# Expert outputs added to the result in memory by the scatters themselves, in place of two scattered halves that are loaded and summed

## The chip, the cores and the metric

One core of a Trainium2 chip runs the whole program in one launch. The engines are PE (matrix products), DVE (vector work), ACT (activations), POOL (GpSimd, which also issues the indirect DMAs) and SP (which issues plain DMAs). The metric is the device time of one execution in microseconds.

## What is computed

A cross-attention block on 2048 tokens (16 tiles of 128), and behind it a layer in which each token goes through two of eight experts, chosen by a gate. The second part is the one that matters here:

```python
x = x + xattn(layernorm(x), ctx, ...)
h = layernorm(x)
gate_logits = einsum('nsd,de->nse', h, gate_w) + gate_b
_, top_idx = top_k(gate_logits, 2)
all_out = relu(einsum('nsd,edo->nseo', h, expert_w) + expert_b)
x = x + take_along_axis(all_out, top_idx[..., None], axis=2).mean(axis=2)
```

## The kernel before

The attention is a pipeline over 64 groups (16 tiles, four groups of four heads each). `walk` calls `slot(b, k)` on every engine for the slots -4 to 69; each engine's slot does its piece of several groups and tiles in an order written out by hand, and engines wait for one another by semaphores.

The experts are computed in two ways. The last three tiles (13 to 15) are **dense**: all eight experts for each token (`dense`, 12 pieces of two experts), weighted by the gates and summed on DVE into `acc[0]` to `acc[2]`, which SP stores to `out[13]` to `out[15]`. The first 13 tiles (NS) are **gathered**. As soon as a tile's gate is known, DVE finds for each token its next free place in the regions of its two experts (`place`, `filled`, lines 1674 to 1688), and POOL scatters the token's normalized row into the region of each (`slots`, line 1378). A row has 256 values, the token's number, and one more that tells which of its two experts has the higher place. In slots 60 to 62 DVE builds a table of jobs (`count_blocks`, `experts_of_jobs`, `rows_of_jobs`, lines 1462 to 1510): a job is a block of 128 rows of one expert, and there are NJ = 33 jobs, enough for any routing. An expert's last block is moved back so that it ends with the region's last row; rows that an earlier block has done are dropped (`job_drop` puts their index out of bounds). From slot 64 on the jobs run:

- SP loads the block's rows (`wanted`, line 1735), at most eight jobs ahead (RING).
- PE turns them (`turn`), ACT and DVE split them into a high and a low part (`jx_hi`, `jx_lo`), PE multiplies with the expert's weights (`product`), with column offsets from words that it loads into registers, ACT applies the relu and the factor 0.5 (`jout`, line 1241).
- DVE computes the row's place in the result (`prepare`, lines 1512 to 1525): `is_high` chooses one of two halves, then `jidx`.
- POOL scatters `jout` to `halves` by `jidx` (lines 1410 to 1414). `halves` has two areas of 13 x 128 rows: each token's two experts write to different areas, so no two scatters touch the same row, and nothing orders them. The semaphores `put0` to `put7` tell of landings; `jout` and `jidx` of job j - 8 must have been sent before they are written again.

Jobs 0 to 10 run in slots 64 to 69 beside the end of the attention, the others behind; eight pieces of the dense tiles lie between jobs, four behind the last. `rstd2` (line 1365), part of the second layernorm of a tile, is on POOL's queue in the slots, too.

Behind the last scatter SP waits for all of them, loads both halves in four parts (SUM_PARTS, line 1743), DVE adds them to `x_all` (`add_halves`, line 1552), and SP stores `x_all` to `out` (line 1749), between the stores of `acc`.

Of the kernel before, what the change touches and what calls it, by code (L numbers as in the profile page):

```python
# [23 lines left out]
F32 = mybir.dt.float32  # L24
# [31 lines left out]
ROW = D + 2  # L56
# [3 lines left out]
FIRST_PACK = NJ - PACK * (WORDS - 1)  # L60
NOWHERE = 8192.0
# [3 lines left out]
def kernel_program(nc, x, ctx_t, ctx_near, itok, w_kvc, w_dq, w_uq_t, w_qr, w_uk_t, w_kr, w_uv_t, w_o,  # L65
                   gate_w, gate_b, expert_w, expert_b, rope, w_kvc_t, out):
    with ExitStack() as ctx:
# [7 lines left out]
        halves = nc.dram_tensor("halves", (2 * NS * P, D), F32)  # L75
# [30 lines left out]
        pack_step = sb("pack_step", [P, NJ])  # L106
# [77 lines left out]
        def gb(name, shape, dt=F32):  # L184
# [18 lines left out]
        late_mem = ExitStack()  # L203
        half = [late_mem.enter_context(nc.sbuf_tensor(f"half{i}", [P, NS, D], F32)) for i in range(2)]
        late_mem.close()
# [27 lines left out]
        is_high = [sb(f"is_high{i}", [P, 1]) for i in range(RING)]  # L233
# [5 lines left out]
        job_region, job_seen, job_drop = sb("job_region", [P, NJ]), sb("job_seen", [P, NJ]), sb("job_drop", [P, NJ])  # L239
# [29 lines left out]
                 *(f"ld_job{i}" for i in range(RING)), *(f"put{i}" for i in range(RING)), "jT_done", "jx_hi_done", "jx_lo_done", "jidx_done", "is_high_done",  # L269
                 "je_done", "jrelu_done", "half_added", "sum_stored",  # L270
                 *(f"ld_half{i}" for i in range(8))]
# [267 lines left out]
        def constants(pool):  # L539
# [13 lines left out]
            pool.wait_ge(S("pack_set"), 1)  # L553
# [72 lines left out]
        SUM_PARTS = [slice(0, 2), slice(2, 6), slice(6, 10), slice(10, NS)]  # L626
# [5 lines left out]
        def job_between(i):  # L632

            return JOBS_BETWEEN.get(i) if isinstance(i, int) else None

# [585 lines left out]
        def _(act):  # L1221
# [14 lines left out]
            def job(j):  # L1236
# [3 lines left out]
                at_least(act, f"put{j % RING}", 16 * (j // RING))  # L1240
# [95 lines left out]
        def _(pool):  # L1336
            opening_pool(pool)

            def slot(b, k):
# [63 lines left out]
                if isinstance(i, int) and i == 8:  # L1403
                    pool.wait_ge(S("counted"), 5)
                if job_between(i) is not None:
                    job(job_between(i))
                for j in jobs_of(i):
                    job(j)

            def job(j):  # L1410
                pool.wait_ge(m["jidx_done"], j + 1)
                pool.wait_ge(m["jrelu_done"], j + 1)
                pool.indirect_dma_start(halves.ap(), bass.IndirectOffsetOnAxis(jidx[j % RING][:, 0:1], 0), jout[j % RING][:], None,  # L1413
                                        bounds_check=2 * NS * P - 1, oob_is_err=False).then_inc(m[f"put{j % RING}"], 16)
# [11 lines left out]
        def _(dve):  # L1426
# [64 lines left out]
            def rows_of_jobs():  # L1491
# [8 lines left out]
                dve.tensor_scalar(job_region[:], job_expert[:], float(CAP), None, ALU.mult)  # L1500
# [10 lines left out]

            def prepare(j):
# [286 lines left out]
```

## Time and profile before

| | us |
|---|---|
| median of 3 runs | 396.51 (395.77 to 397.93) |
| the profiled execution's own time | 394.89 |
| its span, first to last instruction | 393.1 |
| PE busy | 355.2 (90%) |
| DVE, ACT, POOL busy | 288.3, 263.7, 234.0 |

The granted clock of PE is 0.980 on average. Times in the rows are us from the span's start. A row of a timeline gives start, duration, engine, line, operation, what is written and what is read, and in brackets how long the engine had been idle and what ended that. A name with q (POOLq, SPq) is the engine's queue: an instruction that issues, waits or computes with registers, and keeps the engine itself idle.

### The profile page before, as it was taken

The page shows a single profiled execution, that of the slowest core. Times are in us where ns is not written, and L with a number is a line of the kernel's source. Part 1 is how long each engine was busy: PE and PEld are TensorE (multiplying, and loading weights), DVE is VectorE, ACT ScalarE, POOL GpSimd, SP SyncE. Part 2 cuts the span into 40 slices and gives each one's busy share as a digit, 9 for nine tenths or more (in the row PEclk, how much of TensorE's full clock was granted, in tenths as well). Part 3 has the DMA queues.
Part 4 walks back from the last instruction along what each step waited for, and adds up shares of the span by engine and source line. Part 5 has one row for each costly group of instructions (what it writes and reads, how often), then busy time and mean ns, then how long its engine had stood idle before and what let it go on. Part 6 is the DMA issues. An engine that isn't in the chain of part 4 may idle for free.

```text
span 393.1 us, 10356 instructions
## 1 busy us (share of the span) xinstructions
PE 355.2 (90%) x2507; PEld 291.0 (74%) x2507; DVE 288.3 (73%) x1395; ACT 263.7 (67%) x907; POOL 234.0 (60%) x324
## 2 busy tenths in 40 slices
PE   1989999998999999999999999999998788999930
PEld 1866777786688878888878888788886677889720
DVE  2457888787888879888788888888889565444355
ACT  1337777788878878778788788788787544545420
POOL 4616456458976777677676676776764354455500
PEclk9989999999999999999999999999999999999985
DMA  8965030000000000000000000000000364453088
GB/s 282 351 190 203 4 108 3 3 1 29 0 30 1 30 16 11 27 0 27 13 13 27 0 27 0 27 27 0 29 2 29 97 172 123 140 155 109 20 263 290
DMA packets 18934, 28.27 MB, mean 72 GB/s; under 512 B 2892, under 2 KB 16095, under 8 KB 18256
## 3 DMA queue, kind: packets, MB, share of 16 engines
q1 hardware_dynamic: 15248, 20.25, 16.3%
q0 software_dynamic: 2960, 6.94, 4.9%
q10 hardware_dynamic: 688, 0.64, 0.6%
q8 instruction: 16, 0.26, 0.3%
q14 instruction: 22, 0.18, 0.1%
HBM read 17.81 MB, written 10.91 MB: 73 GB/s over the span
## 4 chain that ended last, share of the span: by engine, by line
PE 67%; issue 9%; DVE 8%; POOL 7%; DMA 4%; ACT 1%; SPq 1%; POOLq 0%; ACTq 0%; DVEq 0%
PE psum L1131 11%; PE psum L670 8%; PE psum L671 8%; PE psum L672 8%; PE psum L1088 7%; PE psum L1201 7%; PE psum L1115 6%; DMA half<-halves 2%; POOL prob L1359 2%; PE psum L1178 2%; POOL q_sb L1345 2%; DMA wcat<-in_w_kvc 2%; PE psum L369 2%; PE psum L1010 2%; DVE nsc L1620 1%
## 5 line engine op out<-in xcount | busy, mean ns | idle before, releaser
L1226 ACT ACTIVATE prob<-nsc,nmax 128x128 f32<-128x128 f32 x256 | 100.7, 396 | 37.0 <-DVE nmax L1620 36.2
L1345 POOL TENSOR_TENSOR q_sb<-rope_a,rope_b 128x256 f32<-128x256 f32 x64 | 47.5, 742 | 59.4 <-DVE rope_b L1583 55.3
L1359 POOL TENSOR_TENSOR prob<-prob,prec 128x512 f32<-128x512 f32 x64 | 67.2, 1049 | 7.3 <-DVE prec L1591 7.3
L1131 PE MATMUL psum<-kT_all,qT 128*128 (+1 forms) x512 | 69.2, 279 | 1.1 <-ACT qT L1269 1.1
L1620 DVE CUSTOM_DVE_ANT_0 nsc<-psum,mask 128x128 f32<-128x128 f32 x256 | 58.6, 285 | 13.6 <-PE psum L1131 13.6
L1131 PEld LDWEIGHTS psum<-kT_all,qT 128*128 128x128 f32 x512 | 63.1, 194 | 2.4 <-ACT qT L1269 2.3
L1413 POOL DMA_INDIRECT halves<-jout,jidx x33 | 32.2, 977 | 30.0 <-ACT jout L1241 15.0
L1226 ACT ACTIVATION_READ_ACCUMULATOR prob<-nsc,nmax 128x1 f32 x256 | 48.5, 189 | 0.0
L1088 PE MATMUL psum<-ident,q_sb 128*128 128x128 f32 x256 | 41.9, 287 | 2.2 <-POOL q_sb L1345 1.8
L1088 PEld LDWEIGHTS psum<-ident,q_sb 128*128 128x128 f32 x256 | 26.9, 140 | 21.6 <-POOL q_sb L1345 13.5
L1201 PE MATMUL psum<-pT,v_cur 128*64 128x256 f32 x256 | 41.8, 405 | 0.0
L1269 ACT COPY qT<-psum 128x512 f32<-128x512 f32 x64 | 37.4, 585 | 4.3 <-PE psum L1088 3.1
L1115 PEld LDWEIGHTS psum<-ident,prob 128*128 128x128 f32 x256 | 31.7, 140 | 9.8 <-POOL prob L1359 0.9
L1115 PE MATMUL psum<-ident,prob 128*128 128x128 f32 x256 | 38.6, 273 | 0.4 <-POOL prob L1359 0.3
L1276 ACT COPY pT<-psum 128x512 f32<-128x512 f32 x64 | 36.5, 571 | 0.1
L1378 POOL DMA_INDIRECT slots<-row,place_i x26 | 26.9, 1036 | 16.2 <-POOL row L1373 11.2
L670 PE MATMUL psum<-wo_hi,oT_hi 128*128 128x256 f32 x102 | 33.0, 324 | 3.0 <-issue 1.2
L1288 ACT COPY q_sb<-psum 128x256 f32<-128x256 f32 x64 | 24.1, 376 | 14.4 <-DVE rope_b L1583 14.3
L1582 DVE TENSOR_TENSOR rope_a<-psum,ropeq 128x256 f32<-128x256 f32 x64 | 26.6, 416 | 7.1 <-PE psum L672 7.1
L670 PE MATMUL psum<-wq_hi,qc_hi 96*128 96x512 f32 x64 | 30.8, 481 | 0.0
L671 PE MATMUL psum<-wo_lo,oT_hi 128*128 128x256 f32 x102 | 28.5, 280 | 0.0
L672 PE MATMUL psum<-wo_hi,oT_lo 128*128 128x256 f32 x102 | 28.3, 278 | 0.0
(202 smaller groups left out, 880.0 us busy)
## 6 DMA issues: line engine op xcount, KB each, us to landing
wanted<-slots SPq DMA_DIRECT2D x33, 129.0 KB, 2.2
wo_raw<-in_w_o SPq DMA_DIRECT2D x2, 1024.0 KB, 15.0
we_raw<-in_expert_w SPq DMA_DIRECT2D x1, 2048.0 KB, 9.0
half<-halves SPq DMA_DIRECT2D x4, 512.0 KB, 7.8
x_all<-in_x SPq DMA_DIRECT2D x2, 640.0 KB, 16.4
slots<-pad_row SPq DMA_DIRECT2D x8, 129.0 KB, 3.0
we_raw<-in_ctx_near SPq DMA_DIRECT2D x1, 1024.0 KB, 10.7
out<-x_all SPq DMA_DIRECT2D x2, 512.0 KB, 5.1
```

What stands on the lines that cost most here:

```text
L670: pe.matmul(out_ap, l_hi, r_hi, start=start, stop=False)
L671: pe.matmul(out_ap, l_hi, r_lo, start=False, stop=False)
L672: return pe.matmul(out_ap, l_lo, r_hi, start=False, stop=stop)
L1088: mm = pe.transpose(B_QT[:, P * h:P * h + P], q_sb[r][:, h, :], ident[:])
L1115: mm = pe.transpose(B_PT[:, P * h:P * h + P], prob[r][:, h, :], ident[:])
L1131: mm = pe.matmul(B_S[r][:, h, :], qT[r][:, h, :], batch_keys, start=True, stop=True)
L1201: mm = pe.matmul(B_O[KVC * odd:KVC * odd + KVC, 0:D], v_cur[:], pT[r][:, odd::2, :], start=True, stop=True)
L1226: e = act.activation(prob[r][:, h, :], nsc[r][:, h, :], ACT.Exp, bias=nmax[r][:, h:h + 1], scale=-1.0, accum_out=psum_h[r][:, h:h + 1])
L1269: act.copy(qT[r][:], B_QT[:, :].rearrange("p (h n) -> p h n", h=HG)).then_inc(m["qT_sb"], 1)
L1345: pool.tensor_tensor(q_sb[1 - r][:, :, KVC:P], rope_a[1 - r][:], rope_b[1 - r][:], ALU.add).then_inc(m["rope_joined"], 1)
L1359: pool.tensor_tensor(p[:], p[:], prec[1 - r][:, :].unsqueeze(2).to_broadcast([P, HG, P]), ALU.mult).then_inc(m["prob_normed"], 1)
L1620: e = dve.tensor_tensor_reduce(nsc[r][:, h, :], B_S[r][:, h, :], mask[(k // GPT) % 2][:], -SCALE, BIG, ALU.add, ALU.min, nmax[r][:, h:h + 1])
```

## The change

The 13 gathered tiles of `x_all` (the residual) are stored to `out` early, in four parts, as the tiles get done. Each job's scatter goes to `out` and adds to what stands there (`compute_op=ALU.add`). `halves`, its loads, `add_halves` and the late stores are gone; so is `is_high`, and the row's last value with it. Dropped rows go to a row of one of the dense tiles 13 to 15 (`trash`, by j % 3), which `acc` overwrites at the end, after the last scatter that uses that tile.

Scatters that add must not touch one row at the same time. At most three are under way (PUTS = 3, semaphores `put0` to `put2`, each with a first count of 16 from a small DMA, `prime`): put j waits for put j - 3. For the two before it, a table says whether they may share a token. Jobs of one expert never do. Jobs of two experts don't if tile 5 or tile 9 (CUTS) divides them: the earlier job begins in rows of that tile or later, and the later job ends ahead of it, as tokens lie in a region in their order. DVE keeps `filled` before each tile for that (`before_tile`), and `order_of_jobs` computes the table and packs it, two bits for a job, into three words. POOL loads them to registers ahead of job 1, and each wait's value is the landing of the scatter in question if the bit is set, or of the one three before that.

```diff
-ROW = D + 2
+ROW = D + 1
+PUTS = 3
+PRIMED = 16
+CUTS = (5, 9)
+MEET_PACK = 12
...
+        STORE_PARTS = [slice(0, 4), slice(4, 8), slice(8, 12), slice(12, NS)]
+        def landed(j):
+            return f"put{j % PUTS}", PRIMED + 16 * (j // PUTS + 1)
...
     (ACT, job)
-                at_least(act, f"put{j % RING}", 16 * (j // RING))
+                if j >= RING:
+                    at_least(act, *landed(j - RING))
...
     (POOL, constants: memsets of meet_step, after_one, after_two, apart_one, apart_two)
     (POOL, slot)
+                if piece_of(i - GROUPS + SLOTS - 1, PUTS):
+                    prime(i - GROUPS + SLOTS - 1)
...
+            def load_words():
+                pool.wait_ge(m["meet_words_done"], 1)
+                for q in range(MEET_WORDS):
+                    words[q] = pool.value_load(meet_words[0:1, q:q + 1], min_val=0, max_val=16 * ((1 << 2 * MEET_PACK) - 1))
+            def may_meet(j, back):
+                q = (j + MEET_PACK - FIRST_MEET) // MEET_PACK
+                last = FIRST_MEET - 1 + MEET_PACK * q
+                return (words[q] >> (2 * (last - j) + back - 1)) & 16
+            def prime(r):
+                pool.dma_start(primer.ap()[r:r + 1, :], token[0:1, :]).then_inc(m[f"put{r}"], 16)
             def job(j):
+                if j == 0:
+                    pool.wait_ge(m["sum_stored"], 16 * len(STORE_PARTS))
+                if j == 1:
+                    load_words()
                 pool.wait_ge(m["jidx_done"], j + 1)
                 pool.wait_ge(m["jrelu_done"], j + 1)
-                pool.indirect_dma_start(halves.ap(), ..., bounds_check=2 * NS * P - 1, oob_is_err=False).then_inc(m[f"put{j % RING}"], 16)
+                if j >= PUTS:
+                    at_least(pool, *landed(j - PUTS))
+                for back in range(min(PUTS - 1, j), 0, -1):
+                    at_least(pool, f"put{(j - back) % PUTS}", may_meet(j, back) + PRIMED + 16 * ((j - back) // PUTS))
+                    pool.sem_inc(m["waits_passed"], 1)
+                pool.indirect_dma_start(out.rearrange("t p d -> (t p) d"), ..., bounds_check=TILES * P - 1, oob_is_err=True, compute_op=ALU.add
+                                        ).then_inc(m[f"put{j % PUTS}"], 16)
...
     (DVE, behind prepare(0) and prepare(1) in slot 64)
+            def order_of_jobs():
+                step = m["table_step"]
+                starts = [before_tile[:, c, :] for c in CUTS]
+                dve.wait_ge(S("meet_set"), 2)
+                dve.tensor_scalar(job_end[:], job_skip[:], float(P), None, ALU.add)
+                for n, start in enumerate(starts):
+                    dve.tensor_tensor(cut_step[n][:, 0:NE - 1], start[:, 1:NE], start[:, 0:NE - 1], ALU.subtract).then_inc(step, 1)
+                for back, after in ((1, after_one), (2, after_two)):
+                    dve.tensor_tensor(after[:, back:NJ], job_expert[:, back:NJ], job_expert[:, 0:NJ - back], ALU.is_gt)
+                dve.wait_ge(step, 20)
+                for n in range(2):
+                    dve.tensor_tensor(cut_weighed[n][:], passed[:], cut_step[n][...].to_broadcast(shape), ALU.mult).then_inc(step, 1)
+                dve.wait_ge(step, 22)
+                for n in range(2):
+                    dve.tensor_reduce(job_cut[n][:], cut_weighed[n][:], AX.X, ALU.add).then_inc(step, 1)
+                dve.wait_ge(step, 24)
...              (16 more of at most 33 columns: in_high, in_low, apart, after, scan, meet_words)
+                dve.tensor_scalar(meet_words[:], meet_packed[:, FIRST_MEET - 1::MEET_PACK], 16.0, None, ALU.mult
+                                  ).then_inc(m["meet_words_done"], 1)
...
     (DVE, rows_of_jobs)
-                dve.tensor_scalar(job_region[:], job_expert[:], float(CAP), None, ALU.mult)
     (DVE, prepare)
-                dve.tensor_scalar(is_high[j % RING][:], wanted[j % RING][:, D + 1:ROW], job_region[:, j:j + 1], float(NS * P),
-                                  ALU.is_lt, ALU.mult).then_inc(m["is_high_done"], 1)
+                if j >= RING:
+                    at_least(dve, *landed(j - RING))
...
+                trash = token[:, NS + j % PUTS:NS + j % PUTS + 1]
+                dve.scalar_tensor_tensor(out=jidx[j % RING][:], in0=wanted[j % RING][:, D:D + 1], scalar=job_drop[:, j:j + 1],
+                                         in1=trash, op0=ALU.max, op1=ALU.min).then_inc(m["jidx_done"], 1)
...
     (DVE, slot, for each gathered tile)
+                    dve.tensor_copy(before_tile[:, bass.ds(t - 2, 1), :].rearrange("p a n -> p (a n)"), filled[:])
-                    dve.tensor_tensor(row[j][:, D + 1:ROW], place_sum[:], place_hi[:], ALU.subtract)
...
     (SP, ahead of the row loads)
+                for ts in STORE_PARTS:
+                    sp.wait_ge(m["x2_done"], ts.stop)
+                    sp.dma_start(out[ts].rearrange("t p d -> p t d"), x_all[:, ts, :]).then_inc(m["sum_stored"], 16)
...
     (SP, behind the row loads: the loads of halves and the stores of x_all are gone)
+                for r in range(PUTS):
+                    sp.wait_ge(m["acc_step"], sum_steps(r + 1, 0))
+                    at_least(sp, *landed(max(range(r, NJ, PUTS))))
+                    sp.dma_start(out[NS + r], acc[r][:]).then_inc(m["dense_stored"], 16)
```

## Rows read from the trace of the kernel before

**Rows 1.** Stretches: span, busy us of engines (instructions), clock, DMA share, GB/s.

```profile
200.00:300.00 100.00, 99.33 (x745) 81.93 (x743) 84.51 (x456) 80.26 (x294) 69.13 (x94) 1.00 0.05 16
312.00:340.00 28.00, 24.50 (x175) 21.44 (x174) 15.92 (x75) 12.89 (x37) 14.35 (x15) 1.00 0.50 144
340.00:368.00 28.00, 27.29 (x188) 24.36 (x187) 12.97 (x52) 14.96 (x44) 15.56 (x16) 1.00 0.39 119
368.00:393.10 25.10, 8.17 (x40) 6.36 (x38) 12.32 (x18) 4.26 (x11) 2.92 (x3) 0.76 0.67 217
```

**Rows 2.** Chain of waits from 368 us: start, duration, what.

```profile
370.98 0.04 issue
371.02 0.03 POOLq L1413
...
371.76 2.06 DMA halves<-jout,jidx
...
376.39 9.15 DMA half<-halves
```

**Rows 3.** Timeline of DVE and of SP's queue at the end.

```profile
378.67 0.42 DVE L1545 TENSOR_TENSOR acc<-eout 128x256 f32<-128x256 f32 x1
388.94 0.37 SPq L1749 DMA_DIRECT2D out<-x_all  x1
```

**Rows 4.** DMA issues: name, queue, count, KB each, median us to landing.

```profile
wanted<-slots SPq DMA_DIRECT2D x33, 129.0 KB, 2.2
slots<-pad_row SPq DMA_DIRECT2D x8, 129.0 KB, 3.0
out<-x_all SPq DMA_DIRECT2D x1, 384.0 KB, 3.7
```

**Rows 5.** Timeline of DVE around the table and the first jobs.

```profile
303.48 0.39 DVE L1494 TENSOR_TENSOR weighed<-passed,row_step 128x231 f32<-128x231 f32 x1
...
305.21 0.23 DVE L1510 TENSOR_SCALAR job_drop<-job_seen,token 128x33 f32<-128x33 f32 x1
...
310.31 0.20 DVE L1524 SCALAR_TENSOR_TENSOR jidx<-is_high,job_drop,wanted 128x1 int32<-128x1 f32 x1
311.35 0.42 DVE L1610 TENSOR_TENSOR xT_lo<-psum,xT_hi 128x256 fp32r<-128x256 f32 x1 [0.83 <-ACT xT_hi L1261]
...
313.91 0.42 DVE L1521 TENSOR_TENSOR jx_lo<-psum,jx_hi 128x256 fp32r<-128x256 f32 x1 [1.69 <-ACT jx_hi L1233]
```

**Rows 6.** Timeline of PE: gate product of tile 14, turns 2 and 3.

```profile
312.05 0.26 PE L676 MATMUL psum<-wg_hl,xT_hi 128*128 128x16 f32 x1
...
313.06 0.63 PE L1010 MATMUL psum<-ident,wanted 128*128 128x128 f32 x4 [0.42 <-ACT pT L1276]
```

**Rows 7.** Line 1517: durations in ns, least/median/most.

```profile
L1517 DVE TENSOR_SCALAR is_high<-wanted,job_region x33: 198/207/214, 308.7 to 368.6; 128x1 f32<-128x1 f32 x33
```

**Rows 8.** Timeline of POOL, and the landings of line 1413.

```profile
2.02 0.73 POOL L529 DMA_DIRECT2D seg_i<-in_itok  x1
...
315.91 0.97 POOL L1413 DMA_INDIRECT halves<-jout,jidx  x1 [1.72 <-ACT jout L1241]
...
370.25 0.97 POOL L1413 DMA_INDIRECT halves<-jout,jidx  x1 [0.30 <-issue]
DMA to landing us min/median/max: 2.1/2.6/4.7
```

**Rows 9.** Register steps on PE's queue, lines 1022 and 990: ns.

```profile
L1022 PEldq ALU_OP  x61: 36/36/41, 309.8 to 369.2; - x61
L990 PEldq TENSOR_LOAD <-job_words x5: 300/305/357, 307.0 to 338.0; - x5
```

**Rows 10.** Timeline of POOL and PE around tile 15's second norm.

```profile
321.35 0.97 POOL L1413 DMA_INDIRECT halves<-jout,jidx  x1 [0.70 <-DVE jidx L1524]
322.33 0.59 POOL L1365 TENSOR_TENSOR rstd<-veps,half_neg 128x1 f32<-128x1 f32 x1
323.49 0.44 PE L1140 MATMUL psum<-ident,row 128*128 128x128 f32 x2 [0.98 <-DVE row L1696]
```

More of the change, by code:

```diff
@@ L105, in kernel_program @@
         job_no, block_at = sb("job_no", [P, NJ]), sb("block_at", [P, NS])
-        pack_step = sb("pack_step", [P, NJ])
+        pack_step, meet_step = sb("pack_step", [P, NJ]), sb("meet_step", [P, NJ])
+        after_one, after_two = sb("after_one", [P, NJ]), sb("after_two", [P, NJ])
+        apart_one, apart_two = [[sb(f"apart{n}_{i}", [P, NJ]) for i in range(2)] for n in range(2)]
         pad_row = sb("pad_row", [P, ROW])
@@ L1408, in slot @@
                     job(j)
+            words = {}
+            def load_words():
[8 more added lines that the diff above has]
+                pool.dma_start(primer.ap()[r:r + 1, :], token[0:1, :]).then_inc(m[f"put{r}"], 16)
             def job(j):
+                if j == 0:
+                    pool.wait_ge(m["sum_stored"], 16 * len(STORE_PARTS))
+                if j == 1:
+                    load_words()
                 pool.wait_ge(m["jidx_done"], j + 1)
                 pool.wait_ge(m["jrelu_done"], j + 1)
-                pool.indirect_dma_start(halves.ap(), bass.IndirectOffsetOnAxis(jidx[j % RING][:, 0:1], 0), jout[j % RING][:], None,
-                                        bounds_check=2 * NS * P - 1, oob_is_err=False).then_inc(m[f"put{j % RING}"], 16)
+                if j >= PUTS:
[3 more added lines that the diff above has]
+                    pool.sem_inc(m["waits_passed"], 1)
+                pool.indirect_dma_start(out.rearrange("t p d -> (t p) d"), bass.IndirectOffsetOnAxis(jidx[j % RING][:, 0:1], 0),
+                                        jout[j % RING][:], None, bounds_check=TILES * P - 1, oob_is_err=True, compute_op=ALU.add
+                                        ).then_inc(m[f"put{j % PUTS}"], 16)
             pool.wait_ge(S("flag_done"), 1)
@@ L1545, in dense @@
                     dve.tensor_tensor(acc[n][:], eout[0][:, 0, :], eout[0][:, 1, :], ALU.add).then_inc(m["acc_step"], 1)
-            def add_halves(n):
-                ts = SUM_PARTS[n]
-                for h in range(2):
-                    dve.wait_ge(m[f"ld_half{2 * n + h}"], 16)
-                    at_least(dve, "half_added", 2 * n + h)
-                    dve.tensor_tensor(x_all[:, ts, :], x_all[:, ts, :], half[h][:, ts, :], ALU.add).then_inc(m["half_added"], 1)
             def slot(b, k):
@@ L1601, in slot @@
                     prepare(1)
+                    order_of_jobs()
                 if job_between(i) is not None:
@@ L1710, in _ @@
                     dense(f)
-                for n in range(len(SUM_PARTS)):
-                    add_halves(n)
             with dve.Else():
```

81 lines of the change are left out of this document (47 added, 34 removed).

## The prediction

> **What bounds the kernel now.** Read first the busy time by stretch [rows 1]. From 340 to 368 us PE is busy 27.29 of 28 us: the 33 jobs and the dense tiles are bound by PE. From 368 to the end it is busy 8.17 of 25.10 us; most of the last 25 us belong to something else. The chain of waits says to what [rows 2]: the last scatter into `halves` starts at 371.76 and lands 2.06 us later, then 9.15 us of the chain are the loads of `halves`, and behind them come the last additions and stores. The work that isn't a sum of halves is over much earlier: the last dense tile's result `acc[2]` is there at 378.67 + 0.42 = 379.09, and the last store of `x_all` is issued only at 388.94 [rows 3]. So PE's own line ends 14 us ahead of the span of 393.1 us, and the change removes what lies between. The question is what it puts on PE's line, and whether scatters that add can keep up with it.
>
> **The new end.** No halves are loaded, added or stored behind the last scatter; left are three stores of 128 KB. The last, of `acc[2]`, waits for `acc[2]` and for put 32. One transfer of that size takes 2.2 us from issue to landing as a load, 3.0 as a store in a row of eight [rows 4]; I take 2.6. After the last landing, 388.94 + 3.7 = 392.64 [rows 3, 4], the span goes on for 0.46 us. Were nothing else changed, the end would be 379.1 + 2.6 + 0.5 = 382.2.
>
> **The order table on DVE.** `order_of_jobs` adds 24 instructions behind `prepare(1)`, four of them 231 elements wide, the others at most 33. The nearest rows are the ten of `rows_of_jobs`, two of them wide: from 303.48 to the start of the last at 305.21, nine steps in 1.73 us, 0.19 each [rows 5]. 24 x 0.19 = 4.5 us; 3.0 if the short ones follow one another at 0.1, 5.4 if the durations add up. I take 4.4, as the shares of wide ones are alike. DVE had just finished `jidx(1)` at 310.31 + 0.20; then it waited 0.83 us ahead of `xT_lo(14)`, which stands behind the table now and starts at about 314.7 in place of 311.35 [rows 5]. PE's gate product for tile 14 waits for it, and in PE's order `turn(2)` and `turn(3)` stand behind that: they start at 313.06 now, after an idle 0.42 us; the gate product lies from 312.05 to the beginning of that idle time, 312.64 [rows 6]. They would start at 314.7 + 0.4 for `xT_lo` + 0.5 for the gate, about 315.6. ACT's `jx_hi(2)` and DVE's `jx_lo(2)`, now 313.91, follow. So PE's line moves by 2.5 us (1.1 to 3.5 by the bounds), and as PE is full later on, it isn't made up.
>
> **DVE's savings.** `is_high` goes, 33 x 0.20 us [rows 7], but it counts only where DVE is late, at the first two jobs and at job 32, and less where it overlaps the next operation. I take 0.3 us there and 0.1 for `job_region`. The copy to `before_tile` takes the place of the subtraction into `row`, one for one.
>
> **POOL: what each scatter gets.** Three things change.
> - Issue. A plain scatter holds POOL 0.97 us, and the next follows 0.30 later at the soonest [rows 8]: 1.27 each, while puts 1 to 32 come at (371.76 - 315.91) / 31 = 1.80 on average. The trace has no adding one. From below 0.97; from above twice that, a second list of addresses for everything. A direct DMA over 128 partitions takes 0.73 [rows 8], so a list of addresses costs 0.24; with one more I take 1.2, and 1.5 with the gap.
> - Registers. Each look back is a shift, a mask, an addition, a wait and an increment. An ALU step takes 0.036 us on PE's queue [rows 9] and the gap to the next instruction 0.04 [rows 2]: about 0.35 for one look, 0.7 for two. POOL's queue works ahead of its engine, so this shows only where a scatter is waited for.
> - Landing. Put j waits for put j-3, so the spacing is at least (X + 0.74) / 3, X from start to landing, 0.74 from the last register move (371.02) to the scatter (371.76) [rows 2]. A plain scatter takes 2.1 to 4.7, median 2.6 [rows 8]. An adding one reads its target first: from below 2.1, from above a load and a scatter in series, 2.2 + 2.6 = 4.8. I take 3.5, the middle, which gives a spacing of 1.41; 4.8 gives 1.85.
>
> The Trainium skill ("Collectives: The Full Stack", section "The bandwidth ceiling") says that a transfer which adds needs two source reads, with two read descriptors where a copy has one, and speaks against this change; no row here shows it. By that count POOL writes three lists for two, 0.97 x 1.5 = 1.46 as an estimate, 1.76 with the gap: just under the 1.80, and the sum would be the same.
>
> So at my values POOL keeps up. Put 32 starts at 371.76 now; with PE's line 2.6 us later and 0.7 of register work it starts near 375.0 and lands at 378.5, 3 us ahead of the new `acc[2]`. Where the tables do demand a wait, it is short: the routing of the reference's inputs gives 29 jobs with rows (4, 5, 3, 4, 3, 3, 3, 4 blocks for the experts), and by the two cuts six of the 33 must wait for the scatter two back (10, 12, 19, 20, 23, 25), one of them (19) also for the one before; the four idle jobs at the end belong to one expert and don't wait. A wait for two back costs some 3.5 + 0.74 - 2 x 1.80 = 0.6, job 19's 2.4, and the following spacings of 1.5 make them up.
>
> **Who stands behind POOL.** `rstd2` for tile 15 is in POOL's queue behind put 4: put 4 starts at 321.35, `rstd2` only at 322.33, DVE's `row` follows, and PE waits 0.98 us for that [rows 10]. Later register work (0.5 us at put 4) lands on PE's line: +0.5; 0 if PE's shift hides it, +1.4 if X is 5 and put 4 waits for put 1. Put 1 loads three words first, 0.31 us each [rows 9] and at most as much again for the checks behind it: 1.9 us, from the table's end at 314.7 to 316.6. Put 1 starts at 315.91 now [rows 8], so its `jout` was there by 315.2 and comes at 317.7 with PE's 2.5 us: the load costs nothing, and put 1 starts near 318.6.
>
> **Costed at nothing.** The four early stores go out on SP's queue as tiles 3, 7, 11 and 12 are done, the last some 40 us ahead of put 0, in stretches where DMA is busy 5% [rows 1] and SP only waits. The three priming DMAs, 0.73 each, fall in three of the 64 groups of heads, some 4.3 us each, and POOL is idle 31% of the time from 200 to 300 us [rows 1], 1.3 us a group; without that cover 2.2 us. The added memsets, of 33 columns each, lie in the opening; the first scatters of the kernel come much later.
>
> **Sum.** `acc[2]` at 379.1 + 2.5 + 0.5 - 0.4 = 381.7; store and end 2.6 + 0.5: span 384.8 against 393.1, 8.3 us less. The profiled execution took 394.89 us, 1.8 over its span and 1.6 under the median of 396.51. Forecast: 396.5 - 8.3 = 388.2.
>
> **Rivals.**
> - The table is hidden. If PE finds DVE's late results in its idle time (3.5 us in 312 to 340, 28 less 24.50 [rows 1]), `acc[2]` stays at 378.8 and the end is 381.9: 11.2 less, 385.3. Against it: the gate product stands ahead of two turns in PE's order. 12%.
> - POOL becomes the bound, on the slower side. From put 1 at 318.6 the other 31 follow at a spacing s, and the end is 318.6 + 31 s + X + 3.1. At X = 3.5 it decides from s = 1.92 and equals 393.1 at s = 2.19. Issue alone gives that at 1.89 us per scatter, about twice the plain one; landing alone at X = 5.6. With the slowest plain landing and a load in series, X = 6.9, s is 2.55 and the end 407.6: 14.5 more, 411 us. For it: nothing in the trace shows an adding scatter. Against it: one needs nearly twice the plain cost. Slower 14%; about even (s 2.13 to 2.25) 8%; a milder form, with s from 1.92 to 2.13 and 388 to 394 us, 8%.
> - It doesn't do what it says: the waits against registers all demand the scatter before, spacing 3.5 + 0.74 = 4.2, and the end is over 50 us later. Against it: the count of seven jobs. Within the 14%.
>
> **How the numbers follow.** The forecast has 58%, the hidden table 12%, the mild bound 8%: faster by over 0.5% (2 us, about what a measurement of this kernel can tell from no change) 78%, within it 8%, slower 14%. The range reaches from 384.9, the hidden table with the shortest store, to 396, which takes in the bounds of the table, the mild bound and half of the even case; left out is what is slower.
>
> **What would show it.** DVE's rows of the table between 310 and 315 and `turn(2)` near 315.5; POOL's adding scatters near 1.2 us each with a landing of 3 to 4 us; the last store's issue behind `acc[2]`, not behind put 32; no idle time on DVE or ACT that a landing ends. I'm wrong if scatters take over 1.8 us of POOL or land after more than 5.5, or if the last of them lands behind `acc[2]`.

## The result and the profile after

| | before | after |
|---|---|---|
| median, us | 396.79 (395.29 to 398.05) | 405.32 (402.39 to 406.86) |
| ratio | | 1.021, 95% interval 1.0177 to 1.0243 |
| profiled execution, its span | 394.89, 393.1 | 401.47, 399.6 |
| PE, POOL busy | 355.2, 234.0 | 356.2, 254.3 |

The change is 2.1% slower. The forecast was 388.2, and the range ended at 396.0. The profiled execution of the changed kernel is the fastest of its twelve, 3.9 us under the median, that of the kernel before 1.9 us under its own, so the two traces below show some 2 us less than the medians. Busy time by stretch after the change, to be laid beside [rows 1]:

```profile
200.00:300.00 100.00, 98.64 (x742) 81.58 (x740) 86.80 (x451) 79.41 (x290) 70.69 (x99) 1.00 0.06 21
312.00:340.00 28.00, 21.44 (x152) 19.10 (x153) 16.09 (x74) 11.85 (x35) 15.65 (x11) 0.94 0.64 122
340.00:368.00 28.00, 25.99 (x178) 22.95 (x177) 12.60 (x44) 14.28 (x42) 18.12 (x13) 1.00 0.74 123
368.00:399.60 31.60, 17.30 (x98) 14.08 (x96) 7.87 (x20) 8.68 (x24) 18.93 (x13) 0.84 0.53 70
```

PE is 3.8 us of work behind by 312 us; it loses 3.1 more from 312 to 340 (24.50 before) and 1.3 from 340 to 368 (27.29), and must do it all after 368: 17.30 us there for 8.17. The tail that the change removes is gone, but the work in front of it has grown to more than its length. The end, from the timelines of POOL, DVE and SP's queue, against [rows 2, 3]:

```profile
360.25 1.54 POOL L1467 DMA_INDIRECT out<-jout,jidx  x1 [0.30 <-issue]
365.03 1.54 POOL L1467 DMA_INDIRECT out<-jout,jidx  x1 [3.23 <-DMA out<-jout,jidx]
...
390.07 1.54 POOL L1467 DMA_INDIRECT out<-jout,jidx  x1 [0.67 <-DMA out<-jout,jidx]
391.92 1.54 POOL L1467 DMA_INDIRECT out<-jout,jidx  x1 [0.30 <-DMA out<-jout,jidx]
...
389.36 0.43 DVE L1640 TENSOR_TENSOR acc<-eout 128x256 f32<-128x256 f32 x1
...
392.08 4.96 SPq L1829 DMA_DIRECT2D out<-acc  x3
```

`acc[2]` is there at 389.79, 10.7 us later than the 379.09 of [rows 3], and put 32 starts 2.1 us after that; the forecast had put 32 landed 3 us ahead of `acc[2]`. Job 19, the one that must wait for the scatter before it, stood still for 3.23 us (365.03). What the scatters cost is in the views of line 1467 and of the end of the program (line 73), against [rows 8]:

```profile
L1467 POOL DMA_INDIRECT out<-jout,jidx x33: 1534/1543/1647, 317.1 to 391.9; - x33
  DMA out<-jout,jidx: 7.4, 11
DMA to landing us min/median/max: 3.7/3.8/4.5
...
L73 POOLq DRAIN  x1: 8225/8225/8225, 391.2 to 391.2; - x1
```

A scatter that adds holds POOL 1.54 us for 0.97 and lands after 3.8 us for 2.6 (the second line: POOL's idle time ahead of scatters that a landing ended, and how often). The last thing in the span is POOL's drain, which ends at 399.4.

In order of time, after less before, from the timelines: POOL's product for the last group of heads (`prob`, group 63) 308.88 to 312.82, +3.9; DVE's `jx_lo(2)` 313.91 to 320.77, 2.9 more; job 7's `jout`, behind `rstd2` of tile 15, 326.0 to 334.9, 2.0 more; job 32's `jout` 370.5 to 381.2, +10.7. Put j starts 0.8 to 1.5 us behind the end of its `jout` in the kernel before; after, 0.9 at job 0, 4.7 at job 17, 7.6 at job 19, 10.3 at job 32.

### The profile page after: what moved, and what is told of

Same layout as the page of the kernel before. It is cut to its first block, busy times and chain, and to the rows that moved or that the text cites. A ratio compares the mean times of both kernels' runs of the same rounds, so it can differ in the third digit from the quotient of the medians.

```text
span 399.6 us, 10604 instructions
## 1 busy us (share of the span) xinstructions
PE 356.2 (89%) x2507; PEld 291.3 (73%) x2507; DVE 290.4 (73%) x1377; ACT 264.1 (66%) x907; POOL 254.3 (64%) x335
## 4 chain that ended last, share of the span: by engine, by line
PE 46%; DVE 16%; issue 16%; POOL 10%; DMA 5%; ACT 3%; POOLq 2%; DVEq 1%; ACTq 0%
PE psum L1155 9%; PE psum L694 5%; PE psum L1112 5%; PE psum L696 5%; PE psum L695 5%; PE psum L1139 4%; DMA out<-jout,jidx 4%; PE psum L1225 4%; DVE nsc L1709 3%; POOL prob L1384 3%; POOL q_sb L1370 3%; POOL slots L1403 2%; PE psum L1202 2%; DMA wcat<-in_w_kvc 2%; PE psum L381 2%
## 5 line engine op out<-in xcount | busy, mean ns | idle before, releaser
L1467 POOL DMA_INDIRECT out<-jout,jidx x33 | 51.1, 1547 | 27.9 <-ACT jout L1266 8.5
L1155 PEld LDWEIGHTS psum<-kT_all,qT 128*128 128x128 f32 x512 | 62.1, 192 | 3.4 <-ACT qT L1294 3.0
```

The source lines that it names most:

```text
L1155: mm = pe.matmul(B_S[r][:, h, :], qT[r][:, h, :], batch_keys, start=True, stop=True)
L1467: pool.indirect_dma_start(out.rearrange("t p d -> (t p) d"), bass.IndirectOffsetOnAxis(jidx[j % RING][:, 0:1], 0), jout[j % RING][:], None ...
```

## Experiments

Ratios are against the kernel before in the same set, with their 95% intervals; 1% is 4.0 us. Three questions: what costs ahead of the jobs, what the adding costs, and whether a version of the change is faster than both kernels.

### Ahead of the jobs

**The copy alone, in the kernel before.**

```diff
+                    dve.tensor_copy(before_tile[...t - 2...], filled[:])
                     dve.tensor_tensor(place[:], B_E[:, RANKS:RANKS + NE], filled[:], ALU.add)
```

> The kernel before, with nothing but the copy of `filled` into `before_tile` added at the head of each gathered tile's place chain on DVE (nobody reads the copy). Theory that the copy costs what the changed kernel lost by group 63 (3.94 us on POOL's probability products): 3.5 to 4.2 us more, about 1% slower, the drift in steps of some 0.3 us per tile. Rival, that the early stores of `x_all` or the narrower rows did it: no change, within 1 us.

Ratio 1.0127 (1.0094 to 1.016): 5.0 us for 13 copies of 8 columns, a little over the 3.5 to 4.2 expected. Group 63 is 5.0 us later against group 0 than before. In part one late piece brings the next: behind the copy at 107.99 us `row` (128x256) falls beside POOL's `wo_lo` and takes 1.23 us for 0.51, and group 15 is 1.2 us late.

**The changed kernel, with the copy in another form.** The same value, `place` less the rank, taken at the end of the chain that places a tile's rows, with one operand in PSUM.

```diff
-                    dve.tensor_copy(before_tile[...t - 2...], filled[:])
...
+                    dve.tensor_tensor(before_tile[...t - 2...], place[:], B_E[:, RANKS:RANKS + NE], ALU.subtract)
```

> The changed kernel, with the copy taken from the head of the place chain: `before_tile` is computed as place less rank, from PSUM, as the chain's last step. Theory of the copy: group 63 comes 3 to 3.9 us earlier than in the changed kernel, and the time falls by as much, to some 0.8 to 1.3% above the kernel before. Rival, that any one more DVE instruction per tile costs this: no gain. Rival, that only POOL's scatters set the end: group 63 earlier, the time less than 1 us better.

Ratio 1.0105 (1.0078 to 1.0133), 4.2 us under the change's 1.021; group 63 at 309.31. The instruction by itself, line view (count: least/median/most ns), first in the changed kernel, with three of its neighbours, then here:

```profile
L1766 DVE COPY before_tile<-filled x13: 160/502/705, 85.8 to 291.5; 128x8 f32 x10, 128x8 f32<-128x8 f32 x3
...
L1767 DVE TENSOR_TENSOR place<-psum,filled x13: 152/153/156, 85.9 to 292.1; 128x8 f32<-128x8 f32 x13
...
L1769 DVE TENSOR_TENSOR taken<-place,gt x13: 166/167/170, 86.1 to 292.3; 128x8 f32<-128x8 f32 x13
...
L1774 DVE TENSOR_TENSOR place_i<-place_sum,place_hi x13: 219/389/400, 86.5 to 292.8; 128x1 int32<-128x1 f32 x13
```

```profile
L1776 DVE TENSOR_TENSOR before_tile<-place,psum x13: 145/151/153, 87.5 to 289.5; 128x8 f32 x10, 128x8 f32<-128x8 f32 x3
```

As many columns, as many times: 151 ns with an operand in PSUM at the end of the chain, up to 705 with all in SBUF at its head. Two things differ, the operand and the place in the order, and operands in SBUF alone don't explain it: `taken`, all in SBUF, is never over 170 in the changed kernel. One tile in DVE's and POOL's timelines, in the changed kernel and then with the subtraction at the end:

```profile
139.99 0.50 DVE L1766 COPY before_tile<-filled 128x8 f32 x1
140.41 0.15 DVE L1767 TENSOR_TENSOR place<-psum,filled 128x8 f32<-128x8 f32 x1
...
139.43 1.04 POOL L1384 TENSOR_TENSOR prob<-prob,prec 128x512 f32<-128x512 f32 x1
```

```profile
138.92 0.16 DVE L1766 TENSOR_TENSOR place<-psum,filled 128x8 f32<-128x8 f32 x1
139.12 0.27 DVE L1768 TENSOR_TENSOR taken<-place,gt 128x8 f32<-128x8 f32 x1
...
138.33 1.04 POOL L1384 TENSOR_TENSOR prob<-prob,prec 128x512 f32<-128x512 f32 x1
```

POOL's `prob` ends at 140.47 and at 139.37. `place`, with an operand in PSUM, runs beside it in 0.16 us. The chain's first operation with all its operands in SBUF ends 0.02 us behind `prob`: with the subtraction, and in the kernel before, that is `taken` (0.27 to 0.81 us at 12 of the 13 tiles); with the copy at the head it is the copy, at 11 of 13. So the copy puts the wait for `prob` ahead of `place`, and `place` and `taken` come behind it; `place_i` then falls beside POOL's next operations (0.39 us for 0.15). The subtraction comes behind `prob` either way; whether a plain copy would cost more there was not tried.

A larger step comes at one group, at the end of the weight work; DVE's and POOL's timelines there, in the changed kernel:

```profile
94.52 1.80 DVE L1505 TENSOR_SCALAR gt<-logit,top 128x8 f32<-128x8 f32 x1
...
97.53 1.23 DVE L1513 TENSOR_TENSOR gt<-gt,eq_in 128x8 f32<-128x8 f32 x1
...
95.25 1.03 POOL L1384 TENSOR_TENSOR prob<-prob,prec 128x512 f32<-128x512 f32 x1
...
97.43 1.30 POOL L326 TENSOR_TENSOR wo_lo<-wo_all,wo_hi 128x512 fp32r<-128x512 f32 x1
```

`gt`, 8 columns, takes 1.80 us and ends at 96.32, just behind POOL's `prob` (96.28); its second form takes 1.23 and ends at 98.76, just behind `wo_lo` (98.73). Where nothing runs beside them they take 0.22 and 0.17. So a small operation of DVE in SBUF can be held until POOL's operation ends, and what stands behind it waits too. Not each is: `eq_in` (96.70, 0.31 us) ends inside POOL's `m_after`, which lasts from 96.62 to 97.35. In the kernel before, `eq` is held by `prob` in place of the first `gt` (1.73 us), and the second `gt` falls in a gap:

```profile
97.87 0.25 DVE L1458 TENSOR_TENSOR gt<-gt,eq_in 128x8 f32<-128x8 f32 x1
...
98.55 1.28 POOL L314 TENSOR_TENSOR wo_lo<-wo_all,wo_hi 128x512 fp32r<-128x512 f32 x1
```

So the loss is in part an alignment. Against before, less each run's offset at group 0, the start of `prob` drifts by 1.4 us up to group 16 and by 0.4 to 0.7 for each two tiles after that in the changed kernel, 4.4 at group 63; with the subtraction at the end it drifts by 0.1.

**The alignment tried by itself.** Without copy, table and words (the kernel with constant waits, below) the 1.4 us up to group 16 are still there. One instruction of one element is put back where the kernel before wrote the row's last column.

```diff
+                    dve.tensor_tensor(spare[:], place_sum[:], place_hi[:], ALU.subtract)
                     dve.tensor_tensor(place_i[j][:, 0:1], place_sum[:], place_hi[:], ALU.subtract)
```

> The kernel without copy, table and words (constant waits, adding), with one DVE instruction of one element put back where the kernel before wrote the row's last column: place_sum less place_hi into a spare column, in the chain that places a tile's rows. If the 2.2 us by which prob of group 63 is still late there come from where the instructions behind that chain fall against POOL's (row beside wo_lo in the first loops took 1.30 us instead of 0.51), the instruction more makes it sooner: group 63 at about 309, ratio 0.3 to 0.6% lower, 0.993 to 0.997. If they come from something that the change adds (early stores, primes, memsets), or from the work itself, group 63 stays at 311 or later and the ratio at 1.000 or above.

Ratio 0.9981 (0.9957 to 1.0006) for 0.9999 (0.9973 to 1.0025): unclear. Group 63 at 310.35 for 311.02, but the step between groups 14 and 16 (1.2 us) stayed. The expectation was not met: that instruction isn't what decides it. The first `gt` is held here too (1.83 us); what in the change moves it against POOL stays open.

**The order table alone, in the kernel before.**

```diff
                     prepare(1)
+                    order_of_jobs()
```

> The kernel before with the order table's 26 DVE instructions alone, at the same place behind the preparing of jobs 0 and 1 (its inputs are other small arrays of the same shapes, and nothing reads its words; the adding, the copy, the early stores are not there). If the table costs what the prediction put on it, job 2's jx_lo moves from 313.9 to about 316.5 and everything behind it by as much: span 395.8, ratio 1.007 against the kernel before. If the pause that it makes on PE also takes the granted clock down, as the profile after shows in 332 to 336, the row of windows over 312 to 328 has a clock well under the 0.9 to 1.0 of before, and the cost is 4 to 6 us: ratio 1.010 to 1.015. If it were hidden (rival): ratio 1.000 to 1.002.

Ratio 1.0106 (1.0073 to 1.0139), 4.2 us: the second case. The table is the change's, of 24 instructions. Its rows last from DVE's `jidx(1)` to `xT_lo(14)` at 314.79, where the forecast had 314.7. Then windows (columns as in [rows 1]):

```profile
312.00:316.00 4.00, 0.80 (x6) 0.68 (x4) 3.41 (x19) 0.72 (x2) 1.05 (x1) 0.89 0.49 141
316.00:320.00 4.00, 4.00 (x19) 3.79 (x19) 2.39 (x13) 1.13 (x3) 0.00 (x0) 0.50 0.35 95
320.00:324.00 4.00, 4.00 (x27) 3.23 (x27) 2.08 (x10) 1.59 (x5) 1.00 (x2) 0.76 0.22 67
```

PE is busy 0.80 of 4 us while DVE makes the table (3.58 before), and behind that pause the granted clock is 0.50, the lower level of 1.2 GHz, for a whole row: 19 matmuls from 316 to 320 where the kernel before has 34 at 1.00. `jx_lo(2)` comes 3.4 us later than in the kernel before (317.32), `jout` 2, behind the slow row, 5.6 (322.76 for 317.18). The forecast priced the pause and not the clock behind it. It doesn't follow each pause: in the profiled execution of the changed kernel PE was busy 0.85 of 4 us from 316 to 320, and the next 4 us were at 1.00; in that of the kernel without the adding, below, they were at 0.50 behind the same pause.

### The adding

**The changed kernel with scatters that overwrite;** the sum over residual and experts is left out.

```diff
-                                        ..., oob_is_err=True, compute_op=ALU.add
+                                        ..., oob_is_err=True
```

> The changed kernel with scatters that overwrite `out` in place of adding to it (the sum of the residual and the two experts is left out); waits, table, copy and early stores stay. Theory that the adding itself costs the second norm of tile 15 and the end: scatters back at 0.97 us each, landing at about 2.6, `acc[2]` 2 to 4 us earlier (385 to 387), the last put landed ahead of it, the end some 10 us earlier than the changed kernel's 399.6, about 1 to 1.5% faster than the kernel before. Rival, that the register waits and the three in flight bound it: scatters still 1.8 us apart at the end, gain under 3 us.

Ratio 0.994 (0.9913 to 0.9968): 10.7 us less than with the adding, though under the 1 to 1.5% expected. The scatter is back at 0.97 us. `acc[2]`, expected at 385 to 387, comes at 388.56; in this execution the clock fell behind the table's pause, as said above.

**The changed kernel without copy, table and words,** the six waits written as constants for this routing, with the adding and then without it.

```diff
-                    dve.tensor_copy(before_tile[...t - 2...], filled[:])
...
-                    order_of_jobs()
...
-                    load_words()
...
-                    at_least(pool, f"put{(j - back) % PUTS}", may_meet(j, back) + PRIMED + 16 * ((j - back) // PUTS))
+                    at_least(pool, f"put{(j - back) % PUTS}", 16 * (back in MEETS.get(j, ())) + PRIMED + 16 * ((j - back) // PUTS))
```

> The changed kernel without the copy to before_tile, without the order table and without the words: the waits of jobs 10, 12, 19, 20, 23 and 25 are written as constants for this routing. Scatters add, three in flight. If copy and table are the delay ahead of the jobs and POOL's pace the delay behind, the first is gone (prob of group 63 near 308.9, jout 1 near 314.7) and the second stays: put 32 at about 383, landed near 387.5, the last drain of POOL near 390; span 389 to 391, ratio 0.985 to 0.995. If the copy and the table are all that was missed, acc[2] at 379.1 sets the end: span 383, ratio 0.975. If adding also slows the jobs themselves by its traffic, jout 32 comes later than 373.

> As the one before, and the scatters overwrite and don't add (the sum over a token's two experts is left out). What is left of the change is the early stores, the three rings with their waits, and the tail without the sum. If copy, table and adding are together the whole of what was missed, acc[2] ends near 379.5 and the span is 2.8 to 3.1 us behind it: 382 to 383, ratio 0.972 to 0.977. If something else costs as well (early stores, primes, the ring of three, rstd behind put 4), acc[2] comes 2 us or more later than 379.1.

With the adding 0.9999 (0.9973 to 1.0025), without it 0.9711 (0.9688 to 0.9733). The first misses its expectation (0.985 to 0.995): group 63 is still 2.1 us late, and put 32 starts at 387.88, not at 383. The second, 385.65 us, is within 0.5 us of what the forecast says for a change without its table and its late `rstd2` (388.2 - 2.5 - 0.5 = 385.2). Its end, timelines of DVE and SP's queue:

```profile
380.28 0.42 DVE L1639 TENSOR_TENSOR acc<-eout 128x256 f32<-128x256 f32 x1
...
374.14 6.92 SPq L1826 DMA_DIRECT2D out<-acc  x3
```

The span, 383.4, ends 2.7 us behind `acc[2]`; the forecast's tail was 3.1. The closeness of the whole is in part luck: group 63 is 2.2 us late here (311.09) and `acc[2]` 2.0 us later than the sum's 379.1 - 0.4 = 378.7, and in the profiled executions the span is 9.7 us under the one before, not 11.3. So the adding costs 0.0288 x 396.8 = 11.4 us with nothing else beside it. In the run that adds, POOL around job 19 and at the end:

```profile
355.99 1.54 POOL L1466 DMA_INDIRECT out<-jout,jidx  x1 [0.30 <-issue]
360.89 1.54 POOL L1466 DMA_INDIRECT out<-jout,jidx  x1 [3.35 <-DMA out<-jout,jidx]
362.74 1.55 POOL L1466 DMA_INDIRECT out<-jout,jidx  x1 [0.31 <-ACT jout L1267]
364.58 1.54 POOL L1466 DMA_INDIRECT out<-jout,jidx  x1 [0.30 <-issue]
...
387.88 1.54 POOL L1466 DMA_INDIRECT out<-jout,jidx  x1 [0.30 <-issue]
```

Scatters follow each other at 1.85 us, in most pairs from job 19 on. At the jobs that the tables hold, the distance is longer than that by 1.96 (job 12), 3.05 (19), 1.18 (23) and 1.17 (25): 7.36 us together; jobs 10 and 20 didn't wait beyond it.

**The adding alone, in the kernel before,** eight under way and no waits between jobs; both halves begin as copies of `x_all`, so the output counts it too often.

```diff
-                                        bounds_check=2 * NS * P - 1, oob_is_err=False)
+                                        bounds_check=2 * NS * P - 1, oob_is_err=False, compute_op=ALU.add)
...
+                        sp.dma_start(halves.ap()[rows, :]..., x_all[:, ts, :]).then_inc(m["half_filled"], 16)
```

> The kernel before with scatters that add, alone: eight semaphores, no waits between jobs, its own list of rows, and the halves filled from x_all ahead of the jobs (so x is counted three times in the output). If the adding's issue on POOL is what binds, a scatter takes 1.54 us and two follow each other in 1.85: jobs come every 1.80 us on the mean, so POOL falls behind in the runs of three and cannot make it up; put 32 starts at about 376 instead of 371.8 and lands in about 4 us instead of 2.1, and the span is about 399, ratio 1.012 to 1.02. If it's the three puts in flight and the waits between jobs that bind, and not the issue, put 32 starts within 1 us of before, only the landing counts, and the ratio is 1.004 to 1.006.

Ratio 1.0147 (1.0115 to 1.0178): the first case. Line view, put 15 in POOL's timeline, and put 15 in that of the kernel before:

```profile
L1415 POOL DMA_INDIRECT halves<-jout,jidx x33: 1534/1546/1910, 313.5 to 378.6; - x33
DMA to landing us min/median/max: 2.7/4.0/5.8
...
346.60 1.54 POOL L1415 DMA_INDIRECT halves<-jout,jidx  x1 [0.73 <-ACT jout L1241]
```

```profile
343.60 0.97 POOL L1413 DMA_INDIRECT halves<-jout,jidx  x1 [1.99 <-ACT jout L1241]
```

With no wait at all put 32 starts at 378.6, 6.8 us later than the 371.76 of [rows 2] (376 was expected). 3.0 us of that are there at put 15, most of them behind `rstd2`, which stands behind put 4 (`jout` 6 is 0.4 late, `jout` 9 2.95). The other 3.8 are POOL's pace: in the kernel before, puts 15 to 32 start (371.76 - 343.60) / 17 = 1.66 us apart, closer than the mean of 1.80, and here 1.88. With the waits it is 387.88 - 2.1 for the late group 63 = 385.8: the 7 us more fit the 7.36 of the waits. That is the adding's bill at put 32: some 7 us without a wait, and 7 of waits that this pace can't make up. The time grows by less, since the end without adding was `acc[2]`'s.

### Repairs

**`rstd2` of tile 15 ahead of put 3,** in the changed kernel.

```diff
+                if isinstance(i, int) and i == GROUPS + 2:
...
+                    pool.tensor_tensor(rstd2[:], veps2[:], half_neg[:, 0:1], ALU.pow).then_inc(m["rstd2_done"], 1)
-                if g == 3 and live(t - 1, TILES):
+                if g == 3 and live(t - 1, TILES) and not (isinstance(i, int) and i == GROUPS + 3):
```

> The changed kernel with `rstd2` of tile 15 put ahead of put 3 on POOL's queue in place of behind put 4. Theory that its queueing cost 2.3 us and the clock's drop at 332 to 340 us: DVE's row of tile 15 some 3 us earlier, clock 1.00 there, `acc[2]` 2 us earlier. If POOL's scatters are bound by their own 1.85 us spacing, the end moves by less than 1 us; if they only follow PE, by 2 to 3.

Ratio 1.0289 (1.0251 to 1.0328): slower than the change. `rstd2` came no sooner than in the trace of the change (330.37), as PE ran here at a granted clock of 0.50 from 320 to 324 behind the table's pause, and there at 1.00; against the run with scatters that overwrite, whose clock fell in the same way (332.42), it came 2.0 us sooner. What paid is POOL: put 3 went from 327.48 to 332.08, POOL was behind for the rest of the kernel, and put 32 started at 397.5. That a wait taken off PE at POOL's expense gains nothing where POOL is the bound fits this, but with the two clocks the traces don't show how much of it is which.

**No scatters for jobs without rows,** with the subtraction at the end of the chain. 29 of the 33 jobs have rows here; the scatters of the other four only lengthen POOL's line.

```diff
+                if j < SURE:
+                    put(j)
+                else:
+                    with pool.If(words["jobs"] > j):
+                        put(j)
...
+                    at_least(sp, f"put{r}", ((((jobs + (PUTS - 1 - r)) * 171) >> 9) << 4) + PRIMED)
```

> The kernel with the copy at the end of its chain, and the scatters of jobs 26 to 32 behind a branch on the number of jobs that have rows (29 here), so that the last four are not issued. If POOL's pace and its drain set the end, as in the run with the copy at the end (put 32 at 389.6, span 396.9), four scatters of 1.85 us are saved there: the last one is put 28, at about 382, and the span follows it by some 7 us, 389 to 390; acc[2], held by the landings of eight jobs ago, comes near 387 and would give 390: ratio 0.990 to 0.997. If the landings alone held the end, or a branch costs POOL as much as a scatter, the ratio stays at 1.005 to 1.010.

Ratio 0.9972 (0.9938 to 1.0006) for 1.0105: 5.3 us, just above the 0.990 to 0.997 expected. The last scatter starts at 382.98, and POOL no longer sets the end: `acc[2]` at 390.07 does, 2.7 us ahead of the span of 392.8. It is held from the front (PE's pause at the table, with a clock of 0.50 from 316 to 320) and by landings: ahead of a job's `jx_lo` DVE waits for the landing of the job eight before, and PE waits 4.0 us for `jx_lo` behind 340 us.

**The table in parts, the early jobs by one word, `rstd2` between put 3 and put 4.**

```diff
                     prepare(1)
-                    order_of_jobs()
+                    order_of_jobs(0)
+                if isinstance(i, int) and i == GROUPS + 1:
+                    order_of_jobs(1)
...
+                if isinstance(i, int) and i == GROUPS + 2:
+                    order_of_jobs(2)
...
+                if j < MEET_FROM:
+                    return words["early"]
```

> As the one before, and the order table is cut into three parts that stand where DVE waits anyway (behind the preparing of job 1, ahead of that of job 2, behind that of job 6); jobs 1 to 3 go by one word (the first expert has four jobs or more), which is known before the jobs, and the three words are read at job 4; rstd2 of tile 15 goes between put 3 and put 4. If the table's cost is its place, not its work, jout 1 is back at 314.7 to 316 and the windows over 312 to 328 show the granted clock of before; put 28 comes at about 378, acc[2] at about 381, span 384 to 387, ratio 0.970 to 0.982. If the table costs wherever it stands, or the adding scatters slow DVE and POOL themselves, jout 7 is no earlier than in the run before and the ratio is no lower than 0.99.

Ratio 0.9967 (0.9943 to 0.9992), where 0.970 to 0.982 was expected. The first half of the expectation nearly holds: `jout` 1 ends at 316.6 (314.7 to 316), with group 63 1.4 us later than in the kernel before, and the granted clock is 1.00 in every row from 308 to 324. The second doesn't: POOL waited for the words.

```profile
321.84 1.54 POOL L1487 DMA_INDIRECT out<-jout,jidx  x1 [0.30 <-issue]
322.87 1.13 POOL L1440 TENSOR_TENSOR rstd<-veps,half_neg 128x1 f32<-128x1 f32 x1
328.51 1.58 POOL L1487 DMA_INDIRECT out<-jout,jidx  x1 [4.51 <-ACT jout L1269]
```

DVE had the words at 325.03, and put 4 started 3.5 us after that: three loads to registers, with what follows each, and the register steps of the job. POOL's queue, line view:

```profile
L1450 POOLq TENSOR_LOAD <-meet_words x3: 288/293/305, 325.1 to 326.2; - x3
L1450 POOLq FUSED_REGOPS  x3: 147/147/152, 325.4 to 326.5; - x3
L1450 POOLq SEQ_ASSERT  x3: 18/18/18, 325.6 to 326.7; - x3
```

**The words sooner.** The last part of the table is split and moved behind the preparing of job 3 and of job 5.

```diff
-                if isinstance(i, int) and i == GROUPS + 2:
-                    order_of_jobs(2)
...
+                if isinstance(i, int) and GROUPS < i < GROUPS + 3:
+                    order_of_jobs(i - GROUPS + 1)
```

> The kernel with the branch and the table in parts, with the last part of the table moved forward: its in_high, in_low and apart behind the preparing of job 3, the rest behind that of job 5, so that the three words are there at about 321 instead of 325.0. If put 4 waited for the words and their loading (it started at 328.5, 6.7 us behind put 3), it now starts at about 325, the last put comes 3 us sooner, near 381, and acc[2], which the landings of eight jobs ago hold, near 387: ratio 0.987 to 0.992. If what the early puts gain is lost again at the waits between jobs (19 and the five others), put 28 stays at 383 to 384 and the ratio at 0.996.

Ratio 0.9935 (0.9908 to 0.9962), 393.82 us: faster than both kernels, by 2.6 us against the one before and by 2.7% against the change. The expectation is met in part: put 4 starts at 325.91, 2.6 us sooner, the last put at 382.00, and `acc[2]` is there at 387.69, 0.7 us later than said; the ratio is above the 0.987 to 0.992 expected. Stretches from 312 us, and what PE waited for from 340 on (us, times, longest):

```profile
312.00:340.00 28.00, 24.44 (x177) 21.72 (x176) 18.11 (x80) 12.89 (x37) 17.52 (x12) 1.00 0.70 134
340.00:368.00 28.00, 22.17 (x146) 19.12 (x145) 8.79 (x27) 12.01 (x35) 17.56 (x12) 1.00 0.60 100
368.00:391.70 23.70, 15.64 (x81) 13.05 (x80) 7.30 (x18) 7.34 (x19) 11.06 (x8) 0.88 0.46 65
...
PE psum L1049 <- DVE jx_lo L1642: 7.6, 7, 2.0
```

The stretch from 312 to 340 is as full as before the change (24.50) and at full clock. What is left is the adding: from 340 to 368 PE works 22.17 us where it had 27.29, as it waits for `jx_lo`, and DVE, ahead of `jx_lo`, for the landing of the job eight before.

## Why the prediction was wrong, step by step

1. **"Copy ... one for one"** failed. It was put at nothing; alone it costs 5.0 us, and in another form almost none of it. The rows that should have warned are those of `gt` in the kernel before: 8 columns, 0.22 us at the least and 1.05 at the median (line 1450). The operation removed came late in the chain, behind POOL's `prob`; the one added stood at its head, was held until `prob` ended, and put the rest of the chain behind that. What POOL does beside it was not looked at. Part of the 5.0 comes once, when a later operation falls beside another of POOL's; a run without the copy is late by as much at the same groups, by another operation.
2. **"PE's line moves by 2.5 us"** held: 2.9 behind the late group 63 (3.4 with the table alone), and the rows of the table take 4.5 us for the 4.4. But its price alone was 4.2, as in that run the granted clock was 0.50 for 4 us behind PE's pause; the sum had no such term.
3. **The scatter's size** was off: "I take 1.2, and 1.5 with the gap" measured 1.54 and 1.85, so the adding takes 0.57 us of POOL and not the 0.24 of one list. The landing, 3.5, measured 3.8. The Trainium skill ("Collectives: The Full Stack", section "The bandwidth ceiling") counts a second source read with its own descriptors for a transfer that adds; the estimate from it, 1.46 and 1.76 with the gap, was nearer than the value taken, and the trace agrees with it to within 6%. That POOL writes a third list is not shown by any run.
4. **"The following spacings of 1.5 make them up"** is the step that decided, and with it "at my values POOL keeps up". The sum compared POOL's spacing with a mean, 1.80, and puts 15 to 32 come every 1.66. So 1.85 falls behind with no wait at all, though it is under the 1.92 from which the rival was said to decide: with the adding alone put 32 is 6.8 us late, 3.8 of them since put 15. And as no spacing is shorter than the jobs' own, every wait stays: 7 us for the jobs of the table. Averaged over puts 1 to 32, from 322.89 to 391.92, s is 2.23. With the rival's own formula, from the put 1 of the trace: 322.9 + 31 x 2.23 + 3.8 + 3.1 = 398.9 for a span of 399.6; that its last terms fit is luck, as the formula ends with a store, and what ended the span is POOL's drain. So what came is "POOL becomes the bound", above the point where it breaks even, with a chance of 14%; it got there by the sum of issue and waits, and the forecast had weighed each by itself ("issue alone", "landing alone").
5. **`rstd2` behind put 4**, "+0.5 (0 to 1.4)", came to 2.0 to 2.3, and to 1.5 in the two runs that add without a table: puts 3 and 4 were late themselves, and DVE stood still for 3.73 us at `row`. PE was busy 1.08 of 4 us then (328 to 332), and the granted clock was 0.62 in the next 4.
6. **The tail** held: 2.7 us behind `acc[2]` for 3.1, where POOL is not in the way. So did early stores and priming DMAs at nothing: the run without copy, table and adding is within 0.5 us of what the sum gives for it, with the luck named there.

In ratios: 0.9711 for what is left without the three; +0.0288 for the adding; +0.0211 for copy, table and words together (1.021 less 0.9999). The forecast, 0.979, had 0.0076 for all of these.

## What to carry to other kernels

A queue that can just keep pace can't absorb a single wait: compare its spacing with the arrivals where they come closest and not with their mean, then add the waits to the spacing before asking whether it is the bound. Before an instruction on DVE is put at nothing, look at what POOL does beside it, and which operations a hold there would push back. A short table on the line that feeds PE costs its own time and can cost the clock behind PE's pause; with the table cut in parts that lie where DVE waits anyway, and the other repairs, PE's work from 312 to 340 was as before (24.44 us for 24.50).

## What the runs showed that was not expected

- A DVE operation of 8 columns in SBUF can be held until POOL's operation ends: 1.80 us instead of 0.22 beside `prob`. Operations of the same size with an operand in PSUM (`place`, `filled`, the subtraction at the chain's end) show 145 to 165 ns at every tile of the traces before, after and with the subtraction, `place` beside `prob` too.
- A shift of less than 0.1 us between DVE and POOL at 95 us goes with whether `eq` or the first `gt` is held. In all 14 traces `gt` is held where it starts at most 0.06 us ahead of POOL's `q_sb` (6 of them), and not where it starts 0.07 us or more ahead. The six are 1.3 to 1.4 us late from group 15 on.
- At the end of the program POOL's drain ran on for 8.2 us; the span ended some 7 us behind the start of the last adding scatter in every run that POOL ended (391.92 and 399.6, 389.6 and 396.9, 387.88 and 395.1). It isn't the adding's alone: in the kernel before, the drain ends 6.2 us behind the start of put 32, hidden by the tail.
- Loading three words takes POOL's queue 1.7 us (325.06 to 326.70) and not the 0.9 of three plain loads: a register step (0.15) and an assertion stand behind each, with gaps. The forecast had allowed 1.9.
